# Two attention passes with a mixture of experts between them: the tokens between the passes in two halves

### What is the reference?

```python
q = _ln(latents, sa_ln_g, sa_ln_b)
x = latents + _mha(q, q, sa_in_w, sa_in_b, sa_out_w, sa_out_b)
qc = _ln(x, ca_q_ln_g, ca_q_ln_b)
kv = _ln(tokens, ca_kv_ln_g, ca_kv_ln_b)
x = x + _mha(qc, kv, ca_in_w, ca_in_b, ca_out_w, ca_out_b)   # 16 heads of 8 channels
...
h = _ln(x, ln_g, ln_b)                                       # the experts
logits = h @ rw.T + rb
vals, idx = jax.lax.top_k(logits, K)                         # K = 2 of E = 8
gates = jax.nn.softmax(vals, axis=-1)
h1 = jax.nn.gelu(jnp.einsum('nd,efd->enf', hf, fc1_w) + fc1_b[:, None, :], approximate=False)  # DFF = 512
eo = jnp.einsum('enf,edf->end', h1, fc2_w) + fc2_b[:, None, :]
mixed = (gathered * gates_f[..., None]).sum(axis=1).reshape(x.shape)
x = x + mixed
...
xn = layer_norm(x, ln_gamma, ln_beta)                        # layer 1, no norm of the context
q = xn @ bit_quant(Wq).T + bq
k = context @ bit_quant(Wk).T + bk
v = context @ bit_quant(Wv).T + bv
probs = jax.nn.softmax(jnp.einsum('bqhd,bkhd->bhqk', q, k) * SCALE, axis=-1)
return residual + (einsum('bhqk,bkhd->bqhd', probs, v) @ bit_quant(Wo).T + bo)
```

### Which lines change?

After the change everything between the passes goes by halves of 224 tokens (units 0 to 3 and 4 to 7).

- The first half's output projection, norm, router and gates run inside windows 5 to 7 of the first pass, the second half's inside the expert products of the first half.
- The norm and q product of layer 1 and all 24 maxima of unit 0 run inside the expert products of the second half; those of the second half's tokens run inside window 0 of the second pass.
- The expert weights are all kept, each in a place of its own: two in `moe`, three in the dead context buffers, three in the dead buffers of the exponentials. The loop over pairs of experts is unrolled.
- A first expert product has 224 columns instead of 448; there are 64 of these chunks instead of 32, each with its gelu.
- The keys of units 0 and 1 and the values of unit 0 of the second pass are made in windows 6 and 7 of the first pass. The ternary weights are made in window 5.
- The projections after the second pass and the store go by halves too.

```diff
+CHUNKS = E * CPE
+HT, HN = TT // 2, N // 2
...
+OUT_AT, LN_AT, ROUTER_AT, GATES_AT, B2_AT = (5, 10), (6, 9), (6, 11), (7, 9), (7, 11)
+LN5_AT, Q2_AT = (0, 9), (0, 11)
+TAIL_BACK, TAIL_FORTH, TAIL_OUT, TAIL_LN, TAIL_ROUTER, TAIL_GATES, TAIL_B2 = 1, 3, 5, 9, 11, 18, 20
+V0_LN, V0_Q, V0_MAX = 4, 6, 21
+V0_TILES = {i: ((2 * (i - 13), 2 * (i - 13) + 1) if i < 19 else (i - 7,)) for i in range(13, CHUNKS - 1)}
...
-        moe = sb("moe", [128, 4 * DFF + CPE * N])
-        w1s = [moe[:, DFF * i:DFF * (i + 1)] for i in range(2)]
+        moe = sb("moe", [128, 4 * DFF + CPE * HN])
+        homes = ([moe[:, 2 * DFF * i:2 * DFF * (i + 1)] for i in range(2)]
+                 + [cxs[:, 2 * DFF * i:2 * DFF * (i + 1)] for i in range(3)]
+                 + [pts[:, 2 * DFF * i:2 * DFF * (i + 1)] for i in range(3)])
+        w1s = [home[:, 0:DFF] for home in homes]
...
 scalar engine
+            def gelu(h, i):
+                g = CHUNKS * h + i
+                act.wait_ge(fc1_full, g + 1)
+                wait(act, fc2_step, g + 1 - CPE)
+                nc.scalar.activation(h1[:, i % CPE], ST[:, 0, i % 2, 0:HN], ACT.Gelu,
+                                     bias=vec[:, B1_AT + i:B1_AT + i + 1]).then_inc(gelu_done, 1)
...
 vector engine, window
-                    if n.s == 0 and n.c == B - 1 and k == 0:
+                    if n.s == 0 and n.c == 5 and k == 0:
                         ternary_weights()
+                    if n.s == 0 and (n.c, k) == OUT_AT:
+                        add_projection(1)
+                        token_stats(2)
+                    if n.s == 0 and (n.c, k) == (6, 2):
+                        token_normalise(2)
...
+                    if n.s == 0 and (n.c, k) == (7, 0):
+                        router_ranks(0)
+                    if n.s == 0 and (n.c, k) == (7, 5):
+                        router_gates(0)
...
 vector engine, between the passes
+            for i in range(CHUNKS):
+                if i == V0_LN:
+                    token_gain(4)
+                if i == V0_Q:
+                    split_q(1)
+                    place_q(v0, 0)
+                    place_q(v0, 1)
+                for j in V0_TILES.get(i, ()):
+                    reduce_tile(v0, j)
...
+                if i % CPE == CPE - 1:
+                    add_expert(1, i // CPE)
...
 tensor engine
+            def fc1(h, i):
+                g = CHUNKS * h + i
...
+                mm(ST[:, 0, i % 2, 0:HN], w1s[i // CPE][:, D * (i % CPE):D * (i % CPE + 1)], hT[:, HN * h:HN * (h + 1)],
+                   start=True, stop=True).then_inc(fc1_full, 1)
+            def fc2(h, i):
+                e, c = i // CPE, i % CPE
+                pe.wait_ge(gelu_done, CHUNKS * h + i + 1)
+                if c == 0:
+                    wait(pe, expert_added, E * h + e - 1)
+                for t in range(HT):
+                    mm_of = mm(ST[0:TP, 1, e % 2, D * t:D * (t + 1)], h1[:, c, TP * t:TP * (t + 1)], w2s[e][:, c],
+                               start=(c == 0 and t == 0), stop=(c == CPE - 1), skip_group_check=True)
+                mm_of.then_inc(fc2_step, 1)
...
+            for i in range(FC1_AHEAD):
+                fc1(1, i)
+            for i in range(CHUNKS):
+                if i + FC1_AHEAD < CHUNKS:
+                    fc1(1, i + FC1_AHEAD)
+                fc2(1, i)
+                if i == V0_LN:
+                    prev = transpose_tokens(4, prev)
+                if i == V0_Q:
+                    prev = project_q(1, 4, prev)
+                for j in V0_TILES.get(i, ()):
+                    max_tile(v0, j)
+                if i == V0_MAX:
+                    misc_free(prev)
+                    transpose_max(v0, 0)
```

More of the change, by code:

```diff
@@ L106, in exists, with later @@
     def exists(self):
-        return self.it is not None or 0 <= self.c < B
+        return 0 <= self.c < B
+    def later(self, d):
+        g = B * self.s + self.c + d
+        return Unit(g // B, None, g % B) if g < 2 * B else None
     def first(self):
-        return self.it is None and self.c == 0
+        return self.s == 0 and self.c == 0
     def tiles(self, k):
@@ L270, in build_kernel @@
         ld_xT = [sem(f"ld_xT{i}") for i in range(2)]
-        ld_exp = [sem(f"ld_exp{i}") for i in range(2)]
+        ld_exp = [sem(f"ld_exp{i}") for i in range(E)]
         padded, v_ones = sem("padded"), sem("v_ones")
@@ L421, in _ @@
             v0 = Unit(1, None, 0)
[L422 to L434, removed]
+            restack(v0 + 1, 1)
+            sp.wait_ge(pv_done, Unit(0, None, B - 1).count(STEPS, STEPS))
+            for e in range(5, E):
+                load_expert(e)
             load_qall(1)
-            load_xT(v0 + 2)
             place(v0 + 1, 0)
-            restack(v0 + 1, 0)
+            place(v0 + 1, 1)
             run_windows(1, window)
-            sp.wait_ge(x_added, 3)
-            sp.dma_start(out.rearrange("(t p) d -> p t d", p=TP), xt[:]).then_inc(stored, 16)
-            sp.wait_ge(stored, 16)
+            rows_out = out.rearrange("(t p) d -> p t d", p=TP)
+            for h in range(2):
+                sp.wait_ge(x_added, 4 + h)
+                sp.dma_start(rows_out[:, HT * h:HT * (h + 1)], xt[:, HT * h:HT * (h + 1)]).then_inc(stored, 16)
+            sp.wait_ge(stored, 32)
         @block.gpsimd
@@ L514, in window @@
             def window(n):
-                if (n + 2).exists():
-                    k_parts(n + 2, None)
+                k_unit = n.later(2)
+                if n.s == 0 and n.c == B - 1:
+                    k_parts(k_unit, None, lambda: gates_exp(0))
+                elif k_unit is not None:
+                    k_parts(k_unit, None)
                 if n.s == 0 and (n + 3).exists():
@@ L720, in _ @@
                 evac_k(u1, i, K_BANKS[i])
-            start_pass(0)
+            start_pass()
             run_windows(0, window)
[L723 to L744, removed]
+            last, v0 = Unit(0, None, B - 1), Unit(1, None, 0)
+            def gelu(h, i):
[4 more added lines that the diff above has]
+                                     bias=vec[:, B1_AT + i:B1_AT + i + 1]).then_inc(gelu_done, 1)
@@ new lines, in _ @@
+            for h in range(2):
+                for i in range(FC1_AHEAD):
+                    gelu(h, i)
+                if h == 0:
+                    evac_po(last)
+                for i in range(CHUNKS):
+                    if i + FC1_AHEAD < CHUNKS:
+                        gelu(h, i + FC1_AHEAD)
+                    if h == 0 and i == TAIL_FORTH:
+                        evac_on(last, MI[:, 0:L])
+                    if h == 1 and i == V0_MAX:
+                        evac_mx(v0, 0)
+                        shift(v0, 0)
@@ L758, in token_ln @@
                     dve.wait_ge(x_added, n)
-                for t in range(TT):
+                ts = token_tiles(n)
+                for t in ts:
                     last = nc.vector.bn_stats(xstat[:, t], xt[:, t])
@@ L843, in place_q @@
             def place_q(n, half):
-                if n.it is None and n.c == 0 and half == 0:
+                if half == 0:
                     dve.wait_ge(qall_loaded, 16 * TERMS * (n.s + 1))
@@ L1070, in _ @@
-            token_ln(3)
-            token_gain(3)
-            split_q(1)
-            start_pass(1)
+            first = u0
+            place_q(first, 0)
+            for j in range(START_TILES):
+                reduce_tile(first, j, banks=4)
+                if j == 3:
+                    place_q(first, 1)
+                if j in (1, 4, 7):
+                    k_second_part(first + 1, j // 3)
+                if j == TILES // 2 - 1:
+                    max_parts(first, 0)
+            run_windows(0, window)
@@ new lines, in _ @@
+            token_stats(4)
+            token_normalise(4)
+            for i in range(CHUNKS):
+                if i == V0_LN:
[6 more added lines that the diff above has]
+                    reduce_tile(v0, j)
+                    if j == TILES // 2 - 1:
+                        max_parts(v0, 0)
+                if i % CPE == CPE - 1:
+                    add_expert(1, i // CPE)
@@ new lines, in project_out @@
+            def project_out(n, done, prev=None):
+                misc_free(prev)
+                pe.wait_ge(*done)
+                layer = (n + 1) // 2
+                ts = range(TT) if n == 0 else range(HT * ((n - 1) % 2), HT * ((n - 1) % 2 + 1))
+                bank = MI if n in (1, 3) else PO
+                for i, t in enumerate(ts):
+                    tile = bank[0:TP, D * i:D * (i + 1)]
+                    mm(tile, attnT[:, TP * t:TP * (t + 1)], watt[:, layer, 3], start=True, stop=False)
+                    last = mm(tile, ones_row[:], rows[0:1, D * layer:D * (layer + 1)], start=False, stop=True)
+                last.then_inc(op_full, 1)
+                return x_added, n + 1
@@ new lines, in router, with transpose_gates @@
+            def router(h, prev):
+                misc_free(prev)
+                pe.wait_ge(hT_ready, 3 + h)
```

(128 more changed lines are left out.)

422 lines of the change are left out of this document (207 added, 215 removed).

### Where does the old version spend its time?

The page is one execution under the profiler, slowest core; times in us unless marked ns, Lnnn a source line. Parts: engine busy times, 40 slices in busy tenths (PEclk is TensorE's granted clock), DMA queues, the critical chain, the costliest instruction groups (busy, mean ns, idle before and its releaser), DMA issues.

```text
span 609.3 us, 16157 instructions
## 1 busy us (share of the span) xinstructions
PE 529.3 (87%) x6582; PEld 375.6 (62%) x6582; DVE 391.1 (64%) x950; ACT 326.5 (54%) x495; POOL 218.6 (36%) x214
## 2 busy tenths in 40 slices
PE   0699848989999999999959898279999999999995
PEld 0487525656676767767637676145666766767674
DVE  5666368888887786777254112486777787877730
ACT  1166223657758677657623344025667676676572
POOL 3559644747594775400026001124041240330000
PEclk9899578999999999999968999577999999999997
DMA  4110644445544535551001820153547537453300
GB/s 155 40 53 2 156 96 89 130 98 136 118 137 111 135 82 142 112 143 62 3 0 37 227 80 15 47 130 78 138 99 184 123 92 177 105 138 85 79 2 16
DMA packets 36987, 58.66 MB, mean 96 GB/s; under 512 B 16308, under 2 KB 20524, under 8 KB 36916
## 3 DMA queue, kind: packets, MB, share of 16 engines
q1 hardware_dynamic: 36596, 57.60, 37.3%
q10 hardware_dynamic: 320, 0.06, 0.1%
HBM read 17.81 MB, written 0.23 MB: 30 GB/s over the span
## 4 chain that ended last, share of the span: by engine, by line
PE 50%; issue 20%; DVE 15%; POOL 6%; DMA 5%; SPq 2%; ACT 1%; POOLq 0%; DVEq 0%; ACTq 0%
PE SM L1210 11%; PE PO L1225 10%; DVE mxp L829 8%; PE ST L1182 8%; PE MI L1132 7%; PE MI L1122 5%; DMA cx<-in_ctx 2%; DVE ksplit L824 2%; POOL cx L480 2%; PE MI L1111 1%; DMA xT<-in_ctxT 1%; POOL kr L489 1%; POOL qbd L461 1%; DVE cstat L801 1%; PE SM L1297 1%
## 5 line engine op out<-in xcount | busy, mean ns | idle before, releaser
L829 DVE TENSOR_REDUCE mxp<-SM 112x1 f32<-112x500 f32 x364 | 236.5, 674 | 78.1 <-PE SM L1210 77.4
L626 ACT ACTIVATE PT<-ST 128x896 f32<-128x896 f32 x192 | 171.5, 912 | 30.1 <-PE ST L1182 29.4
L1210 PE MATMUL SM<-kst,qst 96*112 96x500 bf16 x364 | 143.2, 403 | 10.6 <-DVE mxp L829 9.4
L1182 PEld LDWEIGHTS ST<-qst,kst 98*128 98x128 bf16 x1536 | 94.9, 100 | 37.1 <-issue 10.4
L1182 PE MATMUL ST<-qst,kst 98*128 98x112 bf16 x1536 | 108.1, 214 | 4.0 <-DMA qst<-mrow 4.0
L489 POOL TENSOR_TENSOR kr<-kf,ksplit 128x500 f32<-128x500 f32 x48 | 55.3, 1155 | 135.6 <-ACT ksplit L592 135.6
L1225 PE MATMUL PO<-PT,vaug 125*32 125x112 f32 x3072 | 96.5, 264 | 2.1 <-ACT PT L626 1.5
L1225 PEld LDWEIGHTS PO<-PT,vaug 125*32 125x32 f32 x3072 | 70.3, 110 | 24.7 <-issue 15.4
L1210 PEld LDWEIGHTS SM<-kst,qst 96*112 96x112 bf16 x364 | 47.2, 131 | 44.9 <-DVE mxp L829 33.3
L604 ACT ACTIVATE vaug<-MI 125x512 f32<-125x512 f32 x48 | 28.7, 597 | 77.5 <-PE MI L1132 77.5
L494 POOL TENSOR_TENSOR ksplit<-kr,ksplit 128x500 bf16<-128x500 f32 x48 | 54.4, 1135 | 33.4 <-DVE ksplit L824 33.4
(11 more groups left out here) (131 smaller groups left out, 526.1 us busy)
## 6 DMA issues: line engine op xcount, KB each, us to landing
kst<-ksplit SPq DMA_DIRECT2D x192, 187.5 KB, 3.6
cx<-in_ctx SPq DMA_DIRECT2D x8, 750.0 KB
xT<-in_ctxT SPq DMA_DIRECT2D x8, 750.0 KB, 5.8
moe<-in_w1T SPq DMA_DIRECT2D x8, 256.0 KB, 2.9
moe<-in_w2T SPq DMA_DIRECT2D x8, 256.0 KB, 3.1
qall<-qsplit SPq DMA_DIRECT2D x12, 112.0 KB, 2.3
qst<-qall SPq DMA_DIRECT2D x56, 21.0 KB, 1.9
watt<-in_watt SPq DMA_DIRECT2D x1, 768.0 KB, 6.3
```

What stands on the lines that cost most here:

```text
L626: nc.scalar.activation(PT[:, k % PTB], ST[:, k % 2, :, 0:4 * PC], ACT.Exp, scale=SCALE).then_inc(exp_done, 1)
L829: nc.vector.tensor_reduce(mxp[:, j // 3, j % 3:j % 3 + 1], tile_bank(j, banks), AX.X, ALU.max).then_inc(sm_red, 1)
L1182: last = mm(ST[:, k % 2, cc, PC * p:PC * (p + 1)], kst[n.par][:, 4 * half + p, at:at + 128], qst[n.par][:, 4 * half + p], start=True, stop ...
L1210: mm(tile_bank(j, banks), qst[n.par][0:SROWS, j // 3], kst[n.par][0:SROWS, j // 3, at:at + THIRD], start=True, stop=True).then_inc(sm_full, 1)
```

### What were the times without the change?

| | us |
|---|---|
| time, median of 3 | 616.21 (613.18 to 620.99) |
| the profiled execution's own time | 611.06 |
| its span in the profile | 609.3 |
| PE busy | 529.3 (87%) |
| DVE busy | 391.1 (64%) |
| ACT busy | 326.5 (54%) |
| POOL busy | 218.6 (36%) |

### Did it help?

Change in run time: -3.1%.

The changed kernel takes 594.61 us, the median of 4 runs (592.88 to 595.91). Beside it, on the same chip, the kernel before took 614.69 us (610.52 to 620.99). The ratio is 0.969, with a 95% interval of 0.963 to 0.976: the change makes the kernel about 3% faster, 19 to 20 us. One execution of the kernel before (620.99 us) was over 1.5% slower than its fastest and is left out of the ratio, though not of the median.

What follows compares the result with a forecast made beforehand. Between the passes a chain of small steps, not PE, was taken to set the time. Terms -22 (idle), -6 (clock), +3 (ternary weights), +2 (hand-overs, router's waits) gave -23 us: 593 us, range 582 to 607.

Steps and rivals of the forecast that it cites:

- Idle time: Around and between the passes: of PE's 24.7 us idle, 3 us should stay, a gain of 22 us.
- the router's waits: Between the passes: these waits, together with 64 gelu hand-overs instead of 32, were to cost 2 us.
- Clock: From 310 to 330 and 376 to 412 us: slower clock stretches PE's work at most 11.5 us; 6 us gained.
- Halved products: First expert products: a 224-column instruction, some 290 ns, still hides its 204 ns weight load, so PE's work hardly changes.
- The hand-overs: Expert products: 64 gelu hand-overs instead of 32, with the router's waits, were to cost 2 us.
- Ternary weights: Moved into window 5, where maxima on DVE pace PE: fourteen instructions, 5 us on DVE, 3 us reaching PE.

### Why was the prediction right, and which step missed?

The forecast was 593 us (582 to 607) and faster; measured were 594.6 us, against 614.7 us for the kernel before: 20 us less where 23 were forecast.

**The main cause.** The time fell because the chain between the passes (projection, norm, router and gates ahead of the experts; norm, q product, loads and first maxima behind them) now runs beside matmul work instead of in line with it. With the norm, q product and all 24 maxima behind the experts' products, and all else of the change kept, the kernel took 615.2 us, 0.9996 of the kernel before: the gain was gone. With only the 24 maxima behind them it took 609.4 us, with the first half's projection, norm, router and gates put back between the passes 606.3 us. In the trace of the first of these the stretch between the passes was still 18.0 us shorter than before (92.8 against 110.8), but windows 5 to 7 of the first pass, which had taken up the work, were 22.3 us longer (81.7 against 59.4). So what moved into the windows (with the ternary weights, told below) did no more than pay for itself taken together, and the overlap of layer 1's norm, q product, loads and maxima is as large as the whole net gain.

**Idle time, -22 us forecast.** The forecast took 24.7 us of PE's idle time between and around the passes and left 3. Measured: from the last exponential of the first pass to the first of the second PE was idle 26.0 us before and 6.8 us after, -19.2 us. Of the 26.0, 1.7 us was a wait for an expert's weights, which the forecast did not count and which is gone now that all weights are kept. More than 3 us stayed, since the vector engine's own waits hold expert products: 2.6 us of PE behind its wait for the gates' power and 3.6 us behind its wait for the q loads. The forecast had part of 2 us for the router's waits and nothing for the loads. And idle time came back where the work went: in windows 5 to 7 of the first pass PE was idle 1.5 us before and 9.9 us after, 5.2 of it in the one pause told below.

**Clock, -6 us forecast.** Before, four spells at the half clock lie between 309 and 426 us, 44.4 us long, and PE works 7.8 + 6.4 + 8.0 + 3.4 = 25.6 us in them:

```profile
309.30:323.00 13.70, 7.79 (x22) 4.93 (x23) 7.47 (x22) 2.78 (x4) 5.60 (x4) 0.50 0.00 0
381.00:398.10 17.10, 6.35 (x19) 3.90 (x20) 8.03 (x16) 0.60 (x1) 2.53 (x4) 0.50 0.16 42
404.90:415.10 10.20, 8.01 (x28) 4.27 (x29) 6.72 (x14) 4.53 (x6) 0.99 (x1) 0.50 0.87 190
422.00:425.40 3.40, 3.40 (x43) 2.64 (x41) 1.78 (x4) 0.92 (x1) 2.05 (x2) 0.50 0.00 0
```

If all of that work were twice as fast at the full clock, 12.8 us would be lost in them, and this is a bound from above. The changed kernel has two spells of 3.4 us there, 3.4 us lost by the same reckoning. That is about 9.4 us won, less 3 us lost in a new spell of 6.8 us in window 5 (6.1 us of work): about 6 us in all, the size that was forecast, by an estimate and not by a run that changed the clock alone. The Trainium skill, in TensorE: Matmul & The Clock Gate, section "Terms", takes as penalty the time at half clock times one half. By that page the four spells would be 22.2 us; the rows allow 12.8 us at most, since PE was idle in the rest of them. Where PE waits within a spell, the measured work decides.

**Halved products, no cost forecast.** Right, by the gelu's pace: one chunk in 1.63 us before, one of half the tokens in 0.818 us after. The single instruction, put at some 290 ns, shows 374 ns, but that mean counts overlap and the pace did not suffer. The weight load of 203 ns hid, as said. The hand-overs, for which part of 2 us had been put down, show as 0.5 us of PE waiting for gelus.

**Ternary weights, +3 us forecast: this step missed.** These fourteen instructions had been put at 5 us on the vector engine, of which 3 us should reach PE. In the changed kernel they stood in one block at the start of window 5, which took 6.1 us; PE stood for 5.2 us of it, and behind that pause the clock was at half for 6.8 us, so window 5 grew from 24.1 to 33.9 us. With the fourteen instructions spread over nine steps it took 27.5 us and the kernel 588.2 us, about 9 us less than the changed one by the ratios. What was overlooked: the vector engine's spare time in a window (18.6 us busy of 24.1) did not help against one long block, as PE had only two banks to fill in the meantime, about 1.3 us of reducing; and this pause of PE was paid twice, in the wait and in the clock behind it. The forecast also took the maxima to pace PE in this window, but in the trace of the kernel before PE was busy for 23.8 of its 24.1 us and waited 0.2 us for the vector engine to free a bank. Of the 3.4 us that the spread kernel's window keeps over before, about 1.6 us go with the first half's projection and statistics, which moved there too: without them, and with the block, the window was 32.3 us against 33.9. The rest goes with more vector work, 22.7 against 18.6 us; no run took it alone.

**Why the sum held all the same.** In part by luck: it was helped by what it left out. Window 0 of the second pass, which had six of unit 0's maxima and part of the half-clock spells counted above, fell from 30.0 to 24.5 us (24.5 to 26.1 in the five traces with the change), and the tail after the last exponential from 12.3 to 8.9 us; half of the last projection and of the store now goes earlier, but no run took that alone. These roughly pay for the ternary block. Windows 6 and 7 grew by 4.2 and 7.7 us, mostly with products of keys and values (PE busy 2.7 and 5.9 us more) that left the stretch between the passes, the rest with 1.5 and 1.8 us more of PE's idle time.

Left open is window 0 of the first pass: 29.6 us in the one trace of before, 31.2 to 33.0 us in five traces with the change, with other half-clock spells on the same work.

### What carries over to other kernels?

A serial chain of small steps costs PE's idle time in it (26.0 us here) plus what the slower clock does to the work inside and behind it, so cover it with independent matmul work even where total work stays the same; halving the data to make such work did not slow the products here. Then look at the windows that take the work up: here they gave much of it back. When work moves onto an in-order engine that feeds PE, compare the longest uninterrupted piece with the buffers between the two, not the busy share with the window: about 6 us in one block cost 9.8 us together with the other work moved there, in nine pieces 3.4 us. The same may hold for waits: the two holds of 2.6 and 3.6 us suggest that a wait for a load or for another engine belongs behind the adds that free PE's banks, but no run tried it.

### What did the runs show of the hardware?

The clock fell to half not only behind a long pause of PE. With only the 24 maxima in line behind the products, PE went from the products into the maxima with no idle time over 0.86 us, and the clock fell to 0.50 there and stayed so for 17.1 us, in which PE had matmuls in flight for 15.5 us. With layer 1's norm and q product in line ahead of the maxima too, it was at 0.50 for 30.7 us from the norm on, while PE had matmuls in flight for 20.8 us, and in the maxima for 15.0 of 17.3 us. These matmuls of 500 columns came one per reduction (0.68 us each, a start every 0.6 us), and each took 0.42 us before the clock fell. In window 6 of the kernel before, with the same reductions among other matmuls (PE busy 21.6 of 22.3 us), the clock was 1.00. So a stretch that PE shares with a slower partner can lose its clock as an idle one does.
